# Loading attention's first units during the projections, and inverting the softmax sums batch by batch

## What was changed

Slots, their semaphores and the constants `behind` and the one-rows of `ks` move into an object that lives from the projections to the attention's end. In batches 3 to 6 of the projections SyncE also issues the loads of units 0 to 7 (all of batch 0), two units a batch, and VectorE writes the constants after its last batch. In the attention, the sums of each of the first seven batches are loaded as 128 x 64 values of each kind, inverted by VectorE and stored to DRAM; the gate does this for the last batch alone, and its first loads no longer wait for it.

```diff
+class Units:
+    NSLOT, N_LOAD = 8, 7
+
+    def __init__(self, t, parts_dram, v_dram):
+        self.parts_dram, self.v_dram = parts_dram, v_dram
+        self.qs = [t.sb(f"a_q{n}", [P, GH, S], BF16) for n in range(self.NSLOT)]
+        self.ks = [t.sb(f"a_k{n}", [P, GH, S], BF16) for n in range(self.NSLOT)]
+        self.vs = [t.sb(f"a_v{n}", [P, NBLK, GH, HD + 1]) for n in range(self.NSLOT)]
+        self.behind = t.sb("a_behind", [P, S])
+        self.loaded = [t.sem(f"a_loaded{n}") for n in range(self.NSLOT)]
+
+    def load(self, sp, u):
+        at, slot = u // 2, u % self.NSLOT
+        q, k = self.parts_dram[2 * (u % 2)], self.parts_dram[2 * (u % 2) + 1]
+        heads = slice(at * GH, (at + 1) * GH)
+        row = 0
+        for m in (NPART, NPART - 1, NPART - 2):
+
+            sp.dma_start(self.qs[slot][row:row + m * HD, :, :],
+                         q[0:m, :, heads, :].rearrange("a d h n -> (a d) h n")).then_inc(self.loaded[slot], 16)
+            one = NPART - m
+            sp.dma_start(self.ks[slot][row:row + m * HD, :, :].rearrange("p h n -> p (h n)"),
+                         k[one:one + 1, :, heads, :].rearrange("a d h n -> a d (h n)").broadcast_to([m, HD, GH * S])).then_inc(self.loaded[slot], 16)
+            row += m * HD
+        sp.dma_start(self.vs[slot][:, :, :, :].rearrange("p k h c -> p (k h c)"), self.v_dram[u % 2][at, :, :]).then_inc(self.loaded[slot], 16)
...
+        EARLY = {3: (0, 1), 4: (2, 3), 5: (4, 5), 6: (6, 7)}
...
+                if b in EARLY:
+                    for tensor in range(4):
+                        sp.wait_ge(stored[tensor], 16 * NPART * NHALF)
+                    for kind in (ATTN, FFN):
+                        sp.wait_ge(v_stored[kind], 16)
+                    for u in EARLY[b]:
+                        units.load(sp, u)
 
...
+            nc.vector.memset(units.behind[:, 0:S - P], 0.0)
+            nc.vector.tensor_copy(units.behind[:, S - P:S], cst[:, slice(*col["mask_qk"])])
+            for n in range(units.NSLOT):
+                last = nc.vector.tensor_copy(
+                    units.ks[n][STACK:STACK + MROWS, :, :],
+                    cst[STACK:STACK + MROWS, slice(*col["own_max"])].unsqueeze(2).broadcast_to([MROWS, GH, S]))
+            last.then_inc(behind_set, 1)
+            dve.wait_ge(behind_set, 1)
 
...
+def sums_of(o_dram, kind, b):
+    return o_dram[kind][b * H:(b + 1) * H, HD, :].rearrange("h (q n) -> h q n", q=P // H)
+
+
+def inverse_of(inv_dram, kind, b):
+    return inv_dram[kind][b * H:(b + 1) * H, :].rearrange("h (q n) -> (h q) n", q=P // H)
+
+
...
+        sums = t.sb("a_sums", [P, 2, S * H // P])
+        sums_in, inverted, inverse_out = t.sem("a_sums_in"), t.sem("a_inverted"), t.sem("a_inverse_out")
+        PER = 2 * NG
+        SUMS_AT, INVERT_AT, INVERSE_AT = 10, 15, 13
+        PRESET, N_STEP = 1, 4
...
+            def load_sums(b):
+                for n in range(NOUT):
+                    sp.wait_ge(o_stored[n], GH * 16 * (PER // NOUT) * (b + 1))
+                if b:
+                    sp.wait_ge(inverse_out, 32 * b)
+                for kind in (ATTN, FFN):
+                    sp.dma_start(sums[:, kind, :], sums_of(o_dram, kind, b)).then_inc(sums_in, 16)
+
+            def store_inverse(b):
+                sp.wait_ge(inverted, b + 1)
+                for kind in (ATTN, FFN):
+                    sp.dma_start(inverse_of(inv_dram, kind, b), sums[:, kind, :]).then_inc(inverse_out, 16)
+
+            for u in range(NU):
                 sp.wait_ge(pv_ready, u + 1)
-                load(u + NSLOT)
+                if u + NSLOT < NU:
+                    units.load(sp, u + NSLOT)
+                if u >= SUMS_AT and (u - SUMS_AT) % PER == 0 and (u - SUMS_AT) // PER < B - 1:
+                    load_sums((u - SUMS_AT) // PER)
+                if u >= INVERSE_AT and (u - INVERSE_AT) % PER == 0 and (u - INVERSE_AT) // PER < B - 1:
+                    store_inverse((u - INVERSE_AT) // PER)
+            sp.wait_ge(inverse_out, 32 * (B - 1))
 
...
-            pe.wait_ge(m_step, PRESET)
...
                     pe.wait_ge(exp_done, N_E * (u + 1))
+                    if u == 0:
+                        pe.wait_ge(m_step, PRESET)
                     if u:
...
             nc.vector.memset(ps[:, 6, :], 0.0).then_inc(m_step, 1)
-            nc.vector.memset(behind[:, 0:S - P], 0.0).then_inc(m_step, 1)
-            nc.vector.tensor_copy(behind[:, S - P:S], cst[:, slice(*col["mask_qk"])]).then_inc(m_step, 1)
-            dve.wait_ge(m_step, 3)
-
-            for n in range(NSLOT):
-                last = nc.vector.tensor_copy(
-                    ks[n][STACK:STACK + MROWS, :, :],
-                    cst[STACK:STACK + MROWS, slice(*col["own_max"])].unsqueeze(2).broadcast_to([MROWS, GH, S]))
-            last.then_inc(m_step, 1)
-
             for u in range(NU):
...
+                if u >= INVERT_AT and (u - INVERT_AT) % PER == 0:
+                    dve.wait_ge(sums_in, 32 * ((u - INVERT_AT) // PER + 1))
+                    nc.vector.reciprocal(sums[:, :, :], sums[:, :, :]).then_inc(inverted, 1)
...
-        all_sums = t.sb("g_all_sums", [P, 2, S])
+        last_sums = t.sb("g_last_sums", [P, 2, S * H // P])
...
+            load_x(0)
+            load(0)
             for kind in (ATTN, FFN):
-                sp.dma_start(all_sums[:, kind, :], o_dram[kind][:, HD:HD + 1, :].rearrange("h a n -> h (a n)")).then_inc(sums_in, 16)
+                sp.dma_start(last_sums[:, kind, :], sums_of(o_dram, kind, B - 1)).then_inc(sums_in, 16)
             for at, name in ((0, "bases"), (SLICE * GRID, "slopes")):
                 sp.dma_start(table[:, at:at + SLICE * GRID], A[name].rearrange("t j g -> t (j g)")).then_inc(w_in, 16)
             sp.dma_start(table[:, LOOK - 1:LOOK], A["oscale"].unsqueeze(1)).then_inc(w_in, 16)
             for dst, src in ((gamma, A["gamma"]), (beta, A["beta"])):
                 sp.dma_start(dst[:, :], src.unsqueeze(0).broadcast_to([P, HID])).then_inc(norm_in, 16)
             sp.dma_start(cst2[:, :], A["consts2"]).then_inc(norm_in, 16)
-            for b in range(PAR):
-                load_x(b)
+            load_x(1)
+            load(1)
+            sp.wait_ge(inverted, 1)
             for kind in (ATTN, FFN):
-                sp.wait_ge(inverted, kind + 1)
-                sp.dma_start(inv_dram[kind], all_sums[:, kind, :]).then_inc(inverse_out, 16)
-            sp.wait_ge(inverse_out, 32)
-            for b in range(PAR):
-                load(b)
+                sp.dma_start(inverse_of(inv_dram, kind, B - 1), last_sums[:, kind, :]).then_inc(inverse_out, 16)
...
+                    if b + PAR == B - 1:
+                        sp.wait_ge(inverse_out, 32)
                     load(b + PAR)
...
-            for kind in (ATTN, FFN):
-                nc.vector.reciprocal(all_sums[:, kind, :], all_sums[:, kind, :]).then_inc(inverted, 1)
+            nc.vector.reciprocal(last_sums[:, :, :], last_sums[:, :, :]).then_inc(inverted, 1)
...
+            attention = ctx.enter_context(ExitStack())
+            units = Units(Scope(nc, attention), parts_dram, v_dram)
```

More of the change, by code:

```diff
@@ L238, in _, with project_layer0 @@
                     link(nc.vector.tensor_tensor(out[:, :, HH:HD], out[:, :, HH:HD], hs2[:, :, :], ALU.add))
-def project_layer0(nc, ps, seen, w, cst, col, A, parts_dram, v_dram):
+def project_layer0(nc, ps, seen, w, cst, col, A, units, parts_dram, v_dram):
     with ExitStack() as ctx:
@@ L274, in project_layer0 @@
         ORDER = (2, 3, 0, 1)
+        EARLY = {3: (0, 1), 4: (2, 3), 5: (4, 5), 6: (6, 7)}
+        behind_set = t.sem("behind_set")
         block = ctx.enter_context(nc.Block())
@@ L551, in _, with attend_layer0 @@
             by_pairs(pe, start, batch)
-def attend_layer0(nc, ps, w, cst, col, A, parts_dram, v_dram, o_dram, wqk_dram, wv_dram):
-    NSLOT = 8
+def sums_of(o_dram, kind, b):
+    return o_dram[kind][b * H:(b + 1) * H, HD, :].rearrange("h (q n) -> h q n", q=P // H)
+def inverse_of(inv_dram, kind, b):
+    return inv_dram[kind][b * H:(b + 1) * H, :].rearrange("h (q n) -> (h q) n", q=P // H)
+def attend_layer0(nc, ps, w, cst, col, A, units, o_dram, inv_dram, wqk_dram, wv_dram):
+    NSLOT, N_LOAD = units.NSLOT, units.N_LOAD
     NOUT = 4
@@ L572, in attend_layer0 @@
     MAX_AT, PV_AT = 1, 2
-    N_LOAD = 7
     with ExitStack() as ctx:
         t = Scope(nc, ctx)
-        qs = [t.sb(f"a_q{n}", [P, GH, S], BF16) for n in range(NSLOT)]
-        ks = [t.sb(f"a_k{n}", [P, GH, S], BF16) for n in range(NSLOT)]
-        vs = [t.sb(f"a_v{n}", [P, NBLK, GH, HD + 1]) for n in range(NSLOT)]
+        qs, ks, vs, behind, loaded = units.qs, units.ks, units.vs, units.behind, units.loaded
         pt = [t.sb(f"a_p{n}", [P, GH, START[NBLK]]) for n in range(2)]
@@ L585, in attend_layer0 @@
         rowmax = t.sb("a_rowmax", [P, NBLK * GH])
-        behind = t.sb("a_behind", [P, S])
         masked = t.sb("a_masked", [P, GH * START[NBLK]], BF16)
@@ L589, in attend_layer0 @@
```

(16 more changed lines are left out.)

## What the kernel has to compute

```python
xn = _layernorm(x, axis=-1)
# two attentions on the same xn; q and k come from different projections, v too
scores = jnp.where(causal, jnp.einsum('bqhd,bkhd->bhqk', q, k) / 4.0, -BIG)
probs  = jax.nn.softmax(scores, axis=-1)
s = jnp.einsum('bhqk,bkhd->bqhd', probs, v).reshape(b, s, HID) @ w_o   # ATTN
g = _silu(same_with_the_ffn_weights(xn))                              # FFN
x = x + s * g
# layer 1: delta-rule segment recurrence and a spline lookup, on the layernorm of this x
...
```

## Where the time went without the edit

| | |
|---|---|
| median of 3 runs | 2852.03 us (2851.67 to 2853.09) |
| the profiled execution's own time | 2851.84 us |
| its span | 2850.0 us |
| mean granted TensorE clock | 0.944 of full speed |
| busy share of the span | TensorE 87%, weight loads 66%, VectorE 70%, ScalarE 56%, GpSimd 28% |
| projections end, attention's block begins | 267.0 us |
| attention's last store issued, gate's block begins | 936.7 us, 942.5 us |

### One profiled run, no edit

The page is one execution under the profiler, slowest core; times in us unless marked ns, Lnnn a source line. Parts: engine busy times, 40 slices in busy tenths (PEclk is TensorE's granted clock), DMA queues, the critical chain, the costliest instruction groups (busy, mean ns, idle before and its releaser), DMA issues.

```text
span 2850.0 us, 49701 instructions
## 1 busy us (share of the span) xinstructions
PE 2476.8 (87%) x17540; PEld 1870.9 (66%) x17540; DVE 2002.2 (70%) x6400; ACT 1584.8 (56%) x2869; POOL 784.9 (28%) x891
## 2 busy tenths in 40 slices
PE   4895899999999344379999999999999999999998
PEld 2442344333433233267888889999999999999997
DVE  3433777777776178968889887767777777777675
ACT  2553677777777121245565565555555555555563
POOL 4776365422111365311111111111111111111111
PEclk9987899999999766589999999999999999999999
DMA  2565455544331454241111311011110102010100
GB/s 80 173 192 164 152 185 187 175 126 111 108 107 41 150 202 159 89 139 37 66 42 58 110 36 53 23 39 32 64 37 22 42 22 85 22 40 23 40 12 10
DMA packets 138309, 246.18 MB, mean 86 GB/s; under 512 B 24272, under 2 KB 97488, under 8 KB 132944
## 3 DMA queue, kind: packets, MB, share of 16 engines
q1 hardware_dynamic: 124112, 215.18, 23.2%
q0 software_dynamic: 13952, 27.82, 3.2%
HBM read 158.42 MB, written 84.49 MB: 85 GB/s over the span
## 4 chain that ended last, share of the span: by engine, by line
PE 46%; DVE 7%; ACT 2%; issue 2%; DMA 0%; POOL 0%; SPq 0%; DVEq 0%; POOLq 0%
PE ps L1456 10%; PE ps L1549 7%; PE ps L1532 6%; PE ps L1520 6%; PE ps L1442 5%; PE ps L1509 4%; PE ps L1491 2%; PE ps L1478 2%; PE ps L1539 2%; PE ps L1500 2%; DVE m_delta L1784 1%; DVE m_mem L1793 1%; ACT m_eq L1632 0%; DVE m_sk L1739 0%; DVE m_rowmax L1748 0%
## 5 line engine op out<-in xcount | busy, mean ns | idle before, releaser
L801 DVE CUSTOM_DVE_ANT_0 a_masked<-ps,a_behind 128x128 bf16<-128x128 f32 (+3 forms) x1024 | 446.6, 487 | 139.9 <-PE ps L687 138.2
L1456 PE MATMUL ps<-m_xT,m_wqk 128*128 128x512 f32 x1536 | 421.5, 410 | 12.2 <-DVE m_own L1958 10.4
L773 ACT ACTIVATE a_p<-ps 128x1024 f32<-128x1024 f32 (+2 forms) x384 | 337.9, 881 | 150.2 <-PE ps L712 148.4
L1408 POOL TENSOR_TENSOR m_pr<-m_near,m_prec 128x512 f32<-128x512 f32 x128 | 133.5, 1043 | 806.5 <-DVE m_prec L1758 806.5
L1660 ACT ACTIVATE m_am<-ps,m_rd 64x128 f32<-64x128 f32 x896 | 262.5, 356 | 91.3 <-DVE m_rd L1779 88.7
L1456 PEld LDWEIGHTS ps<-m_xT,m_wqk 128*128 128x128 f32 x1536 | 271.4, 190 | 59.0 <-DVE m_own L1958 10.7
L687 PE MATMUL ps<-a_k,a_q 96*128 96x128 bf16 (+3 forms) x1024 | 232.8, 309 | 80.0 <-DVE a_rowmax L801 46.7
L1532 PEld LDWEIGHTS ps<-m_delta,m_kn 128*128 128x128 f32 x1792 | 236.1, 191 | 40.9 <-DVE m_delta L1784 12.7
L1532 PE MATMUL ps<-m_delta,m_kn 128*128 128x129 f32 x1792 | 241.8, 277 | 16.8 <-ACT m_am L1660 12.9
L1793 DVE TENSOR_TENSOR m_mem<-m_mem,ps 128x258 f32<-128x258 f32 x448 | 183.9, 422 | 96.9 <-PE ps L1532 90.9
L1520 PE MATMUL ps<-m_mem,m_sg 128*128 128x129 f32 x1792 | 240.0, 276 | 12.7 <-DVE m_mem L1793 12.5
(11 more groups left out here) (242 smaller groups left out, 4604.5 us busy)
## 6 DMA issues: line engine op xcount, KB each, us to landing
m_xT<-xt_dram SPq DMA_DIRECT2D x32, 1024.0 KB, 4.8
parts<-p_part SPq DMA_DIRECT2D x192, 128.0 KB, 2.4
a_q<-parts SPq DMA_DIRECT2D x64, 192.0 KB
a_k<-parts SPq DMA_DIRECT2D x64, 192.0 KB
values<-p_v SPq DMA_DIRECT2D x16, 544.0 KB, 4.0
a_v<-values SPq DMA_DIRECT2D x64, 136.0 KB
outs<-a_o POOLq DMA_DIRECT2D x256, 34.0 KB, 2.2
a_q<-parts SPq DMA_DIRECT2D x64, 128.0 KB
```

The lines of the kernel that those rows point to most:

```text
L773: nc.scalar.activation(pt[u % 2][:, h0:h0 + n, START[k]:START[k + 1]], src, ACT.Exp, scale=float(HD) ** -0.5).then_inc(exp_done, 1)
L801: last = nc.vector.tensor_tensor_reduce(masked[:, to:to + wide], ps[:, 4 + at % 2, h * wide:(h + 1) * wide], behind[:, S - wide:S], 1.0, - ...
L1456: last = nc.tensor.matmul(ps[:, bank, :], weights, x, start=(c == 0 and n == 0), stop=(c == KC - 1 and n == 2))
```

## Measured

Change in run time: +0.89%.

The changed kernel takes 2878.49 us (median of 4 runs, 2878.02 to 2884.08) against 2852.56 us: a ratio of 1.0089 with a 95% interval of 1.0077 to 1.0102, so it is 0.9% slower. I had forecast 2837 us.

The account below looks back on a forecast made before the run. The prediction took waits at two stage borders, the attention's start and the gate, as what the change shortens. Its terms, -14.5 +3 +4 +2 -9.5 = -15 us against 2852.56 us, gave 2837 us, range 2828 to 2847.

Parts of the forecast that it names:

- the gain at the attention's start: First stage border: with eight units already in place, VectorE's first row maximum waits only for a 0.5 us memset; about -14.5 us.
- the early loads: Projections: 14 more loads in each of four batches take 8 to 9 us to issue, a bit over SyncE's slack; +3 us.
- this way to the other side: Projections and attention: early loads compete with part stores, batches grow 4 to 5 us, reciprocals delay TensorE; near 2853 us; slower 0.05.
- the reciprocals: Attention: seven reciprocals of about 0.85 us enter; VectorE has idle time but TensorE sometimes waits for it; +2 us in all.
- the constants: End of projections: eight VectorE constant writes hold back five GpSimd operations by up to 1.2 us each, less one gap; +4 us.
- the gate: Second stage border: operands go out at once, first scaling perhaps 6.5 us earlier, second batch's operands about 10 us earlier; -9.5 us.

## Afterwards

### Why the prediction was wrong

**The measured outcome.** The change took the wait for the first units away, worth 15.3 us, and paid 30.8 us for it in the projections and 14.4 us in the attention; the gate gave back about 5. The main cause of the 26 us of loss is the early loads' bytes in SyncE's queue. With one unit loaded early in a batch instead of two, the projections ended at 274.5 us instead of 298.0, and the kernel took 2857.3 us instead of 2878.5. With all early loads put back to the attention's start, the projections ended at 273.5 us; the kernel still took 2886.3 us, because the wait for the first units came back and VectorE then stood 14.3 us for a load of sums.

**Right: the gain at the attention's start.** Forecast -14.5 us, measured -15.3 from the block's begin to the first output. The first score matmul starts with the block instead of 14.6 us after it.

**Wrong, the step that turned the sign: the early loads, forecast at +3 us, cost 24.5.** I counted only issue time, 14 loads of 0.6 us, against SyncE's slack. That part was nearly right: the issues take 8.5 us, SyncE idled 9 to 10 us in each batch up to the sixth, and with a quarter of the bytes and the same 56 issues the projections ended at 272.7 us, no later than without any. What the sum left out is what 1.8 MB do behind the issue. The load of x and the first part stores of the next batch stand behind them in one queue: x landed after 13 and 15 us instead of 4, and the longest issue blocked SyncE for 5 to 6 us (2 to 4 us in the last two batches). Issues and blocked stores together, 14 us and more a batch, overrun the 10 us. Then it feeds on itself: ScalarE may not overwrite a part before its store has landed (26.3 us of waiting), GpSimd waits for ScalarE, VectorE waits for x (31.4 us), and a batch took 32 to 35 us, where those up to the sixth took 27. The last part was made 22 us late, and SyncE finished its stores 10.9 us behind it, where it was 2.4 us before, for the last fourteen loads, 8.5 us of issues, stood straight ahead of the last batch's stores. Which share the late x has and which the blocked stores, and whether the same loads from another engine's queue would cost less, was not tried. In the Trainium skill, "DMA: Bandwidth & Descriptors", section "Queues, rings and completion order", descriptors of one issuing engine's row are consumed in ring order on each DMA engine. By that rule the descriptors of x are taken up behind those of the loads issued ahead of it, and the landing of x, 14.6 us instead of 4, agrees.

I had named this way to the other side, growth of 4 to 5 us a batch from the fourth on, but priced it near 2853 us, no change (its own terms add up to 2854 to 2858), and gave 5% to slower. The four batches behind early loads grew by 5 to 8 us. The old trace held enough to weigh it higher: among the first loads of its attention, once two units were under way, single issues took 1.5 to 3.0 us (at 275 to 286 us), where those before took 0.3 to 0.8.

**Wrong in size: the reciprocals, forecast at +2 us, cost 14.4.** Their length was right (0.95 us, forecast 0.85). But they stood where TensorE waits for VectorE's next row maximum. They stretched its idle time from 0.44 to 1.24 us, and some 2 us after that its clock was granted at half for 3.4 us, so each of the first six cost 2.4 us, 2.5 times its own length. Moved behind the fourth score chunk of their units, where VectorE waits anyway, all seven cost nothing: 612.8 us from the attention's first to its last output against 627.3. In the Trainium skill, "TensorE: Matmul & The Clock Gate", section "What's actually happening", the clock gate of the array is set by how busy the array has been recently. The six drops behind six reciprocals, and none in the old trace between 303 us and the attention's end, agree with that.

**Right in mechanism, too small: the constants.** Forecast +4 us, measured 6.2 (projections end at 273.5 us with the constants there and no early loads, 267.2 before). GpSimd's last large operations took 3.10 us instead of 2.12 beside VectorE's writes. Spread over the first four batches the writes cost nothing at the end: the projections ended at 267.3 us, in a variant with one unit a batch, where they had ended at 274.8. The Trainium skill, "GPSIMD Engine Reference", section "1. Specifications", lists contention of GpSimd with VectorE instructions in a 2-port performance mode or with two SBUF inputs. The traces agree that they hold each other up; which case these writes are, none of them shows. In the changed kernel itself most of this was probably hidden, as SyncE's stores ended 10.9 us behind GpSimd's last part there; that was not tried.

**Wrong in size: the gate, forecast at -9.5 us, gave 5.1, perhaps nothing.** The operands went out 12 us earlier, but they are 2 MB, and gamma, beta and the constants that GpSimd waits for were issued behind them and landed behind them: its first scaling came 19.0 us after the block's begin, 21.1 before. Six variants with the changed kernel's gate took 277.2 to 281.8 us for the same stretch, against 273.9 in the changed kernel and 279.0 in the old one, and their first scaling came 21.6 to 22.8 us after the block's begin, no earlier than in the old kernel. So a gain of the gate's part is not established, and what moves this stretch by 8 us stays open. The last 1.5 us lie in layer 1, which the change does not touch and which varied between 1626.6 and 1633.0 us in the variants; such a difference is not assigned to the change.

**What the parts are worth when they are placed well.** With one early unit a batch and the reciprocals in VectorE's idle time the kernel took 2844.1 us (ratio 0.9963, 0.9948 to 0.9977), and with the constants spread as well 2839.0 us (0.9947, 0.9931 to 0.9964), against 2854.0 us of the kernel before beside them. That is near the 2837 us that I had forecast for the change as it stood, but partly by luck. In the last variant the attention's first output came 14.6 us earlier than in the old trace, as forecast, and the attention took the same time. The 9 us that I had added for loads, constants and reciprocals were gone, and so were the 9.5 us that I had counted on in the gate, which took 2.8 us more than in the old trace.

### What to carry to other kernels

A prefetch into an earlier stage is paid in the queue that carries it: count its bytes as well as its issues, ask which small transfer stands right behind it and which buffer is single, and compare both with the idle time per step. Here the cost had a threshold: half the prefetch cost about 1 us where the whole cost more than it brought. An operation moved into a pipelined stage costs by its place: put it where its engine waits. Here 0.95 us in front of TensorE, which sets the pace, cost 2.4.

### What the runs showed of the hardware that I had not expected

- The time to issue a DMA depends on what is under way: a store with a median of 0.60 us took up to 6.2 us behind 1.8 MB of loads, and never over 1.42 us behind the same number of loads with a quarter of the bytes. The mean busy share of the 16 DMA engines was down to 0.27 while an issue was blocked.
- An idle time of 1.24 us of TensorE in a stretch that is otherwise busy was followed by half the clock, six times out of six, and 16 times out of 16 in the three other variants that kept the reciprocals at that place. With 0.44 us in its place the clock stayed at full from 320 us to the attention's end.
- With all units loaded at the attention's start, a load of 32 KB took 16.9 us to land behind unit loads that were still backed up, and the engine that waited for it in order stood for 14.3 us. The same load of the six later batches took 2.1 to 10.2 us in that kernel.
